# A new order of the work in a gated attention and mixture-of-experts layer, with other PSUM banks for half of the self-attention scores

### What does this kernel compute?

```python
def xattn(q, k, v, Wq, Wk, Wv, Wo, bo, mask):      # q = layernorm(x), k = v = ctx
    dots = einsum('bhid,bhjd->bhij', heads(q @ Wq), heads(k @ Wk)) * SCALE
    attn = softmax(where(mask | causal, lowest, dots))
    return merge(attn @ heads(v @ Wv)) @ Wo + bo
def ffn(x, ...):                                   # x = layernorm(x1)
    q, k, v = split(layernorm(x) @ Wqkv)           # 16 heads of 8
    x = x + softmax(causal(rope(q) @ rope(k).T / sqrt(8))) @ v @ Wproj
    flat = layernorm(x)
    gates = softmax(flat @ Wgate)                  # top 2 of 8, capacity 256
    exp_in = scatter(flat, top_inds, positions)
    return x + gather(gelu(exp_in @ W1 + b1) @ W2 + b2) * gate
x1 = x + tanh(g_xattn) * xattn(layernorm(x), ctx, ...)
out = x1 + tanh(g_ffn) * ffn(layernorm(x1), ...)
```

### What was edited?

The self-attention's second half of scores takes `bank_t` in place of `bank_a`. The loads of the query weights, of the constants and of the self-attention's weights go from ScalarE's queue to SyncE's, the query weights behind the key weights. Two of ten warming products are left out. In the order of TensorE the first projections are keys, then queries. The order of all calls on TensorE, VectorE, ScalarE and GpSimd is another one, and with it the waits that guard the banks; the work in each call is the same. There are 62 products in `keep_busy` calls (57 before).

```diff
-WARM = 10
+WARM = 8
...
-        s_banks = bank_b + bank_a
+        s_banks = bank_b + bank_t
...
             sp.dma_start(wk_sb[:, 0:512], wk[:, 0:512]).then_inc(d_wk[0], 16)
+            sp.dma_start(wq_sb[:, 0:512], wq[:, 0:512]).then_inc(d_wq[0], 16)
+            sp.dma_start(wq_sb[:, 512:1024], wq[:, 512:1024]).then_inc(d_wq[1], 16)
             sp.dma_start(x_all[:, 1, :], x[:, 1, :]).then_inc(d_x[1], 16)
...
             sp.dma_start(wo_sb[:].rearrange("p t d -> p (t d)"), wo).then_inc(d_wo, 16)
+            sp.dma_start(cst[:], const).then_inc(d_cst, 16)
+            sp.dma_start(w5_sb[:].rearrange("p n d -> p (n d)"), w5).then_inc(d_w5, 16)
...
             act.dma_start(first_sb[:], first).then_inc(d_first, 16)
-            act.dma_start(wq_sb[:, 0:512], wq[:, 0:512]).then_inc(d_wq[0], 16)
-            act.dma_start(wq_sb[:, 512:1024], wq[:, 512:1024]).then_inc(d_wq[1], 16)
...
             act.dma_start(small_sb[:], small).then_inc(d_small, 16)
-            act.dma_start(cst[:], const).then_inc(d_cst, 16)
-            act.dma_start(w5_sb[:].rearrange("p n d -> p (n d)"), w5).then_inc(d_w5, 16)
...
             def scores_b(b):
...
                 elif b == 7:
                     b_max[0].wait(pe, b - 1, 1)
                     b_max[1].wait(pe, b - 1, 1)
-                    b_max[0].wait(pe, b - 1, 2)
-                    b_max[1].wait(pe, b - 1, 2)
+                    b_pT[0].wait(pe, b - 1, 2)
+                    b_recT.wait(pe, b - 1)
...
             def turn_b(b, r, c):
                 if (r, c) == (0, 0):
...
-                    elif b >= 6:
-                        b_pT[0].wait(pe, b - 1, 2)
...
+                    else:
+                        b_max[0].wait(pe, b, 2)
...
             def hidden(e):
                 if e == 0:
-                    b_max[0].wait(pe, e + 7, 2)
-                    b_max[1].wait(pe, e + 7, 2)
+                    a_max[0].wait(pe, e + 7, 2)
+                    a_max[1].wait(pe, e + 7, 2)
...
-            turn_xn(0); fill_q(0, 0); fill_k(0, 1); fill_k(0, 0); scores_a(0, 0); fill_v(0, 0); fill_q(0, 1)
-            scores_a(0, 1); fill_v(0, 1); turn_xn(1); fill_k(1, 0); fill_k(1, 1); fill_q(1, 0); fill_q(1, 1)
+            turn_xn(0); fill_k(0, 1); fill_k(0, 0); fill_q(0, 1); fill_q(0, 0); scores_a(0, 0); turn_xn(1)
+            fill_v(0, 1); fill_k(1, 0); fill_v(0, 0); scores_a(0, 1); fill_q(1, 1); fill_q(1, 0); turn_xn(2)
...
-            scores_b(7); keep_busy(3, bank_t[0], b_pT[0], 6, 2); positions(6)
-            keep_busy(3, bank_t[0], b_pT[0], 6, 2); project_v(7)
-            keep_busy(4, bank_t[0], b_pT[0], 6, 2); turn_b(7, 0, 1)
-            keep_busy(4, bank_o, rope_done, 7); turn_b(7, 0, 0); keep_busy(10, bank_o, rope_done, 7); turn_b(7, 1, 1)
-            turn_b(7, 1, 0); keep_busy(3, bank_o, rope_done, 7); pv_b(7); turn_x(0); turn_rec(7)
-            keep_busy(2, bank_b[1], b_max[1], 7, 1); hidden(0); turn_x(1); output_b(7)
+            keep_busy(2, bank_a[0], a_max[0], 7, 2); logits(6); scores_b(7)
+            keep_busy(3, bank_a[0], a_max[0], 7, 2); positions(6)
+            keep_busy(13, bank_a[0], a_max[0], 7, 2); turn_b(7, 0, 0)
+            keep_busy(2, bank_a[0], a_max[0], 7, 2); turn_b(7, 0, 1)
+            keep_busy(13, bank_a[0], a_max[0], 7, 2); turn_b(7, 1, 0); turn_rec(7); project_v(7); turn_x(0)
+            turn_b(7, 1, 1); keep_busy(1, bank_a[0], a_max[0], 7, 2); turn_x(1); hidden(0); pv_b(7); turn_x(2)
```

More of the change, by code:

```diff
@@ L406, in _ @@
[L406 to L410, removed]
@@ L512, in _ @@
[L512 to L516, removed]
@@ L892, in _ @@
+            bias_last(1); base(); add_last(1); bias_last(2); add_last(2); bias_last(3); add_last(3); bias_last(4)
+            add_last(4); bias_last(5); add_last(5); bias_last(6); mix(0); mix(1); add_last(6); bias_last(7)
+            add_last(7)
         @block.tensor
@@ L906, in turn_xn @@
             def turn_xn(a):
[L907 to L910, removed]
+                if a == 4:
+                    wg_ready.wait(pe, a - 4)
                 elif a == 5:
-                    x2_ready.wait(pe, a - 5)
+                    hT_ready.wait(pe, a - 4)
                 elif a == 6:
-                    hT_ready.wait(pe, a - 3)
+                    h2T_ready.wait(pe, a - 6)
                 elif a == 7:
-                    picked.wait(pe, a - 7)
+                    logits_ready.wait(pe, a - 6)
                 else:
@@ L974, in fill_v @@
                 if f == 0:
-                    if a in (3, 6):
+                    if 3 <= a <= 5:
+                        b_max[0].wait(pe, a - 3, 1)
+                    elif a >= 6:
                         b_max[0].wait(pe, a - 2, 1)
-                    elif a == 5:
-                        b_max[0].wait(pe, a - 3, 1)
                     else:
@@ L981, in fill_v @@
                 else:
-                    if a <= 2:
+                    if a in (0, 1, 3):
                         v_ready[1].wait(pe, a - 1)
+                    elif a == 4:
+                        b_max[1].wait(pe, a - 3, 1)
                     else:
@@ L1067, in scores_b @@
                     b_max[1].wait(pe, b - 1, 1)
-                    b_max[0].wait(pe, b - 1, 2)
-                    b_max[1].wait(pe, b - 1, 2)
+                    b_pT[0].wait(pe, b - 1, 2)
+                    b_recT.wait(pe, b - 1)
                 else:
                     v_ready[0].wait(pe, b + 2)
-                    v_ready[1].wait(pe, b + 2)
-                    k_ready[0].wait(pe, b + 4)
-                    q_ready[1].wait(pe, b + 3)
+                    v_ready[1].wait(pe, b + 1)
+                    a_pT[0].wait(pe, b + 2, 1)
+                    a_pT[1].wait(pe, b + 2, 1)
                 km_ready.wait(pe, b)
@@ L1083, in turn_a @@
                 if (r, c) == (0, 0):
-                    if a <= 2:
+                    if 3 <= a <= 4:
+                        b_pT[0].wait(pe, a - 3, 1)
+                    elif a == 5:
+                        b_max[0].wait(pe, a - 3, 2)
+                    elif a == 6:
+                        b_max[0].wait(pe, a - 2, 2)
+                    elif a == 7:
+                        b_pT[0].wait(pe, a - 2, 2)
+                    else:
                         a_pT[0].wait(pe, a - 1, 2)
-                    else:
-                        b_pT[0].wait(pe, a - 3, 2)
                 elif (r, c) == (0, 1):
-                    if a in (3, 5):
+                    if 4 <= a <= 5:
+                        b_pT[1].wait(pe, a - 3, 1)
+                    elif a == 6:
                         b_pT[1].wait(pe, a - 2, 1)
-                    elif a == 4:
-                        b_pT[1].wait(pe, a - 3, 2)
                     elif a == 7:
-                        b_recT.wait(pe, a - 3)
+                        b_recT.wait(pe, a - 2)
                     else:
@@ L1097, in turn_a @@
                 elif (r, c) == (1, 0):
-                    if a in (4, 5, 7):
-                        b_pT[0].wait(pe, a - 2, 1)
+                    if a in (2, 5):
+                        b_max[0].wait(pe, a - 2, 2)
+                    elif 3 <= a <= 4:
+                        b_pT[0].wait(pe, a - 3, 2)
+                    elif a == 6:
+                        b_max[0].wait(pe, a - 1, 2)
                     else:
@@ L1102, in turn_a @@
                 else:
-                    if a in (4, 7):
-                        b_pT[1].wait(pe, a - 2, 2)
+                    if a == 2:
+                        b_max[1].wait(pe, a - 2, 2)
+                    elif a == 3:
+                        b_recT.wait(pe, a - 3)
+                    elif a == 5:
+                        b_pT[1].wait(pe, a - 2, 1)
                     elif a == 6:
-                        b_recT.wait(pe, a - 3)
+                        b_max[1].wait(pe, a - 1, 2)
                     else:
@@ L1137, in turn_b @@
                     if b == 1:
+                        a_pT[1].wait(pe, b + 3, 2)
+                    elif b == 2:
+                        a_pT[1].wait(pe, b + 3, 1)
+                    elif b == 3:
                         a_pT[1].wait(pe, b + 2, 2)
-                    elif b == 3:
-                        a_pT[1].wait(pe, b + 3, 1)
-                    elif b == 6:
+                    elif b == 4:
+                        a_pT[1].wait(pe, b + 2, 1)
+                    elif b == 7:
                         b_recT.wait(pe, b)
@@ L1151, in pv_a @@
                 if r == 0:
-                    if a in (2, 4, 6):
+                    if 3 <= a <= 5:
+                        rope_done.wait(pe, a - 2)
+                    elif a >= 6:
+                        rope_done.wait(pe, a - 1)
+                    else:
                         x1_ready.wait(pe, a - 1)
-                    else:
-                        rope_done.wait(pe, a - 1)
                 else:
-                    if a in (4, 6):
+                    if a == 5:
                         rope_done.wait(pe, a - 1)
@@ L1185, in turn_h @@
```

(130 more changed lines are left out.)

355 lines of the change are left out of this document (162 added, 193 removed).

### What does the profiler show before the change?

How to read it: one execution, slowest core, us unless ns; L and a number is a source line. 1 busy time by engine, 2 the same in 40 slices (tenths; PEclk the granted TensorE clock), 3 DMA queues, 4 the chain that set the end, 5 groups by cost and what they waited for, 6 DMA issues and landing times.

```text
span 242.6 us, 6641 instructions
## 1 busy us (share of the span) xinstructions
PE 229.0 (94%) x2077; PEld 183.7 (76%) x2077; DVE 159.0 (66%) x904; ACT 173.1 (71%) x685; POOL 122.8 (51%) x148
## 2 busy tenths in 40 slices
PE   7879999999999999999999999989997899999994
PEld 2758789779876876988859887658533689999983
DVE  1147686859578759688898798998784252423546
ACT  2147896979969999989985998988129644444542
POOL 2045557480278322567736768694785006657300
PEclk9799999999999999999999999999999999999999
DMA  5958992000000000000000000000001600011152
GB/s 168 308 225 295 336 414 89 3 1 4 0 0 5 3 1 3 1 0 4 4 0 3 23 15 11 3 23 26 14 21 54 155 3 22 32 35 54 39 150 86
DMA packets 12306, 15.97 MB, mean 66 GB/s; under 512 B 1296, under 2 KB 9232, under 8 KB 12144
## 3 DMA queue, kind: packets, MB, share of 16 engines
q1 hardware_dynamic: 10304, 12.02, 14.7%
q0 software_dynamic: 960, 1.98, 2.4%
q10 hardware_dynamic: 1008, 1.56, 2.0%
HBM read 10.95 MB, written 4.60 MB: 64 GB/s over the span
## 4 chain that ended last, share of the span: by engine, by line
PE 67%; ACT 17%; DVE 7%; issue 4%; DMA 3%; POOL 1%; SPq 0%; DVEq 0%; ACTq 0%; POOLq 0%
ACT p_b L468 11%; PE bank L1030 6%; PE bank L1379 6%; PE bank L966 6%; PE bank L1364 6%; PE bank L941 5%; PE bank L1181 5%; PE bank L1167 5%; PE bank L986 5%; PE bank L1111 4%; PE bank L1147 4%; ACT p_a L459 3%; DMA wk_sb<-in_Wk 3%; PE bank L1210 2%; PE bank L1405 2%
## 5 line engine op out<-in xcount | busy, mean ns | idle before, releaser
L468 ACT ACTIVATE p_b<-sm_b,nmax_b 128x128 f32<-128x128 f32 x128 | 49.6, 391 | 11.3 <-DVE nmax_b L598 11.3
L459 ACT ACTIVATE p_a<-sm_a,nmax_a 128x128 f32<-128x128 f32 x128 | 49.7, 396 | 0.6 <-DVE nmax_a L589 0.6
L335 POOL TENSOR_TENSOR p_a<-p_a,rec_a 128x512 f32<-128x512 f32 x32 | 33.1, 1046 | 25.9 <-DVE rec_a L605 25.8
L589 DVE CUSTOM_DVE_ANT_0 sm_a<-bank,mask_all 128x128 f32<-128x128 f32 x128 | 28.8, 286 | 8.9 <-PE bank L1030 7.9
L598 DVE CUSTOM_DVE_ANT_0 sm_b<-bank,causal_bf 128x128 f32<-128x128 f32 x128 | 28.3, 285 | 2.1 <-PE bank L1078 1.9
L459 ACT ACTIVATION_READ_ACCUMULATOR p_a<-sm_a,nmax_a 128x1 f32 x128 | 25.0, 195 | 0.0
L617 DVE COPY pT_a<-bank 128x512 f32<-128x512 f32 x32 | 21.5, 684 | 4.7 <-PE bank L1111 4.6
L468 ACT ACTIVATION_READ_ACCUMULATOR p_b<-sm_b,nmax_b 128x1 f32 x128 | 24.3, 190 | 0.0
L496 ACT ACTIVATE hid<-bank,small_sb 128x256 f32<-128x256 f32 x32 | 12.9, 473 | 14.9 <-PE bank L1379 10.6
L475 ACT COPY pT_b<-bank 128x512 f32<-128x512 f32 x32 | 18.1, 580 | 4.5 <-PE bank L1147 4.4
L1147 PE MATMUL bank<-first_sb,p_b 128*128 128x128 f32 x128 | 19.4, 278 | 1.7 <-ACT p_b L468 1.0
(11 more groups left out here) (151 smaller groups left out, 513.6 us busy)
## 6 DMA issues: line engine op xcount, KB each, us to landing
w_sb<-in_W SPq DMA_DIRECT2D x8, 512.0 KB, 8.8
queue_in<-blank SPq DMA_DIRECT2D x1, 1032.0 KB, 4.4
blank<-queue_in SPq DMA_DIRECT2D x8, 129.0 KB, 2.7
results<-blank SPq DMA_DIRECT2D x1, 1024.0 KB, 8.2
wq_sb<-in_Wq ACTq DMA_DIRECT2D x2, 256.0 KB, 5.7
wk_sb<-in_Wk SPq DMA_DIRECT2D x2, 256.0 KB, 7.3
wv_sb<-in_Wv SPq DMA_DIRECT2D x1, 512.0 KB, 9.9
wo_sb<-in_Wo SPq DMA_DIRECT2D x1, 512.0 KB, 9.4
```

The source lines that it names most:

```text
L335: nc.gpsimd.tensor_tensor(p_a[:, r, c], p_a[:, r, c], rec_a[:, r, c, :].unsqueeze(2).broadcast_to([P, HC, P]), ALU.mult).then_inc(a_norm[c ...
L459: last = nc.scalar.activation(p_a[:, r, c, j, :], sm_a[:, r, c, j, :], ACT.Exp, scale=-1.0, bias=nmax_a[:, r, c, j:j + 1], accum_out=sum_a ...
L468: last = nc.scalar.activation(p_b[:, r, c, j, :], sm_b[:, r, c, j, :], ACT.Exp, scale=-1.0, bias=nmax_b[:, r, c, j:j + 1], accum_out=sum_b ...
L589: last = nc.vector.tensor_tensor_reduce(out=sm_a[:, r, c, j, :], in0=bank_a[c][:, j * P:(j + 1) * P], in1=mask_all[:, a * P:(a + 1) * P], ...
```

### How fast was the old version?

| What | us |
|---|---|
| measured, median of 3 runs | 244.88 |
| the profiled execution's own time | 244.82 |
| its span | 242.6 |
| TensorE busy (94% of the span) | 229.0 |
| ScalarE busy (71%) | 173.1 |
| VectorE busy (66%) | 159.0 |
| GpSimd busy (51%) | 122.8 |
| fillers (`keep_busy`) among TensorE's | 15.8 |

### What was predicted before the run?

The prediction took TensorE to bound the kernel nearly everywhere. From 244.9 us it took 1.3 us off at the start and 0.9 us in the middle, and added 0.3 us in the drain: 243.0 us, range 239.5 to 247.0 us.

### What happened to the run time?

New time over old: 1.0078, so slower.

The changed kernel took 246.50 us (median of 20 runs, 244.90 to 248.22) and the kernel before 244.75 us (20 runs, 244.14 to 247.81). The ratio is 1.0078 with a 95% interval of 1.0051 to 1.0104: slower by 0.8%, inside the predicted range and on the other side of no change than the predicted time of 243.0 us.

What follows compares the result with a forecast made beforehand.

Steps and rivals of the forecast that it cites:

- TensorE bounds the kernel; a new order can take only gaps and fillers: Whole kernel: TensorE busy 229.0 of 242.6 us with the same products; only 13.6 us of gaps and 15.8 us of fillers can go.
- Start: Kernel start: key weights share the engines with less, query weights queued behind; two fewer warming matmuls cost nothing; 1.3 us off.
- Middle: Middle: projections no longer wait for self-attention's maxima, but transposes do; only about 3 us of gaps there; 0.9 us off.
- Drain: Last self-attention blocks: fillers rise from 57 to 62, 1.4 us, partly only covering time; ScalarE's exponentials stay; 0.3 us added.
- the end of the mixture: Mixture's end: it keeps its order, so it changes the time by 0.
- The strongest way to the other side: Blocks 6 and 7: transposes wait for own last maxima, next scores for last transposes and reciprocals; 2.5 us each, 250 us.

### Why was the prediction wrong?

The main cause of the outcome: the order of the calls behind the first 60 us, written for the new banks, makes the way from the output projection of the last cross-attention to the last self-attention scores 3.6 us longer (11.3 us before, 14.9 us after). Only part of that is won back elsewhere. The numbers that show it come from two kernels, each with one half of the change. With only the first 60 us new (loads, warming products, orders) and the rest old, the kernel took 244.31 us beside 244.33 us of the kernel before, ratio 0.9964 (0.9924 to 1.0004), and that way took 11.4 us. With only the part behind 60 us new it took 247.40 us, ratio 1.0131 (1.0108 to 1.0154), and that way took 14.9 us. In the same two kernels TensorE is busy for 78.1 and for 75.1 of the 80 us from 100 to 180 us, as in the kernel before (78.1) and in the change (75.3). Which calls make the way longer is read from the trace and tested for one call only: the scores of self-attention's last block but one start 5.5 us later than before, and steps of this block and of the routing stand ahead of the last sequence's in the lists of GpSimd, TensorE and VectorE.

Point by point:

- *TensorE bounds the kernel; a new order can take only gaps and fillers.* The busy time is indeed 229.0 us in both. The step that failed is what was drawn from it. The sum looked only at the gaps that the order could close, 13.6 us, and had no term for gaps that it could open. The gaps grew to 16.4 us (245.4 - 229.0). Of the 4.5 us of gaps that were counted after 220 us, 0.4 us lie behind the end of the span.
- *Start, 1.3 us off: the key weights land earlier.* They do, the first half by 1.5 us (6.7 us, before 8.2 us), and the keys begin 1.5 us earlier. But the first scores come about 1.1 us later than with the old start, as all queries now come first, and by 24 us TensorE is eight key products behind. The new start as a whole, up to 60 us, is not shown to gain anything: 244.31 us beside 244.33 us, ratio 0.9964 with an interval that reaches 1.0004. With the loads alone put back, the changed kernel took 249.05 us in four executions, 2.5 us more by the medians: the new order of the start needs its key weights early. The Trainium skill says under "Trainium Kernel Development and Optimization", Key Constraints, that transfers issued by several engines all run on the same 16 DMA engines and that several issuers save only issue time. By that rule the gain is one of sequence and not of a quieter queue. The traces agree: the two halves of the key weights landed at 6.7 and 7.3 us with the query weights queued behind them, and at 7.5 and 9.2 us with the query weights on another queue.
- *Middle, 0.9 us off, as projections no longer wait for self-attention's maxima.* The term takes off a wait that wasn't there: from 24 to 200 us TensorE never waits for these maxima in the kernel before, and it doesn't in the changed one. The old order had hidden the wait already. It shows only where order and banks don't fit: with the old order and the new banks, 279.77 us, the transposes wait for the maxima, with the new order and the old banks, 278.23 us, the projections do. From 60 to 100 us TensorE is 0.6 us less idle, from 100 to 180 us 2.9 us more.
- *Drain, 0.3 us on.* This term had the wrong thing in it. It priced the added fillers, which grew by 5 products but by 0.6 us and not 1.4 us, and left out the order of the chain, which costs 3.6 us on the way to the last scores. From there to the first expert layer 0.5 us come back (13.9 us, before 14.4 us). That the end of the mixture adds nothing was right: from the first expert layer on both kernels take 50.4 us. In the kernel before, one call of maxima put behind the routing slots of the sequence ahead was enough to cost 0.5% (ratio 1.0048, 1.0012 to 1.0084). In the changed kernel the opposite move gave 246.36 us, ratio 1.0049 beside 1.0078, the right way but not beyond the intervals; in its trace the way from the last scores to the first expert layer is 1.1 us shorter.
- *The strongest way to the other side: in the last blocks the transposes wait for the block's own maxima, 250 us.* The side was right; the waits it named are not the ones that cost. With the old banks back for the last two blocks the changed kernel took 246.35 us, no less, and its transposes waited for the exponentials as before, 1.11 and 0.48 us. The Trainium skill, "PSUM — Partial Sum Buffer", section "PSUM bank collisions raise a hardware error", tells to guard PSUM by semaphores, by bank and quadrant of partitions or, as the simple version, by bank, and not by address. The kernels here guard by bank; no run here tests a narrower guard. What such a guard can cost shows in the 279.77 us of the old order in the new banks. In the drain of the changed kernel it doesn't bind, but it is near: with one call of maxima moved ahead, the first transposes of the last block wait 0.57 us for a maximum. Whether the new banks force the late place of the scores of the last block but one, no run shows.
- The measured 246.5 us lies in the predicted range of 239.5 to 247.0 us, near its end; within 2% had the highest chance.

Left open: how the 3.6 us divide among the calls of the last chain beside the one tried, whether the new banks force the scores of the last block but one to their late place, and whether a better order for the new banks exists.

### What carries over to other kernels?

In a kernel whose engines each follow a fixed list, a bank assignment and an order are one choice: changing either alone cost 34 or 35 us here, changing both 1.8 us, so neither can be costed by itself. Before a wait is taken off a sum, look in the trace whether the engine waits there at all. Where the bounding engine is over 90% busy, price the gaps that a new order may open as well as those that it may close. Look first at the chain of the last item: here a late call of the item before it, ahead of it in a list, came out at the end of the kernel. And compare the way between two fixed points of the chain, not only the idle time of a stretch: 1.8 of the 2.9 us of added idle time lay where the changed kernel did not fall behind.

### What was not expected?

The same calls on the same data do not always take TensorE the same time. The first 16 query products behind the keys took 3.19 us in the trace of the change and 2.01 us in that of the kernel with only the first 60 us new, with the same calls and loads up to there; the first scores followed at 14.42 and 13.19 us. The granted clock reads 1.00 from 8 to 16 us in both, so it does not tell them apart. In another kernel the stretch from the last output projection to the last scores took 16.5 us at a granted clock of 0.90, where with the same calls in the same order it took 14.9 us at 1.00. Each of these is as large as the effects looked for here. What sets off either is open. Differences of one microsecond between two single executions mean nothing here, unless the same stretch is compared in several traces.
